# One semaphore or two for the row loads of a selective-scan kernel

### Which function is being tuned?

```python
BATCH, SEQ, D, N_STATE, LAYERS = 128, 375, 64, 64, 3     # x: (128, 375, 64) f32

def _ssm_layer(x, A_log, Dp, W_dbc, W_dt, b_dt):
    A = -jnp.exp(A_log)
    dbc = jnp.einsum('ble,ce->blc', x, W_dbc)
    delta, Bm, Cm = jnp.split(dbc, [DT_RANK, DT_RANK + N_STATE], axis=-1)
    delta = jax.nn.softplus(jnp.einsum('blr,er->ble', delta, W_dt) + b_dt)
    dA = jnp.exp(delta[..., None] * A)
    dBx = (delta * x)[..., None] * Bm[:, :, None, :]
    _, hs = jax.lax.associative_scan(combine, (dA, dBx), axis=1)   # h = dA * h + dBx
    y = jnp.einsum('blen,bln->ble', hs, Cm)
    return y + Dp * x

for i in range(LAYERS):
    x = _ssm_layer(x, ...)
    if i < LAYERS - 1:
        x = x[:, :l // 2 * 2].reshape(b, l // 2, 2, d).mean(axis=2)
h = x + attention(layernorm(x))
return h + experts(layernorm(h))
```

### What was edited?

Before, all loads of `rhs_a` count up one semaphore `a_in`, those of `rhs_u` count up `u_in`, and those of `lhs_b` count up `b_in`. Now each of the three is two semaphores, one for the loads of even units and one for those of odd units (`par` is the unit's parity). `count(g, per, c)` is `per` times the number of units before g, plus c; one load adds 16, so 4 loads of `rhs_a` make 64 for a unit and 7 loads of `rhs_u` make 112. In `store_parts`, which is called for unit g+1 while unit g is computed, the wait of before holds for the loads of every unit up to and including g. The wait of now holds for the loads of the units of the same parity, thus up to g-1, whose loads read the device buffer that the store writes. The waits of TensorE name the semaphore of their own parity. No transfer, no instruction of an engine and no order of issue changes otherwise.

```diff
         "x_in0", "x_in1", "yx_in", "xt_made", "xt_used", "d_ps", "d_done", "xd_out",
         "x_ps", "x_done", "z_ps", "z_abs", "z_done", "c_ps", "c_done", "b_ps", "b_done", "u_ps", "u_done",
         "delta", "u_made", "xp_made", "d_split", "b_split", "u_split", "d_out", "b_out", "u_out", "d_rep", "b_rep", "u_rep",
-        "a_in", "u_in", "b_in", "mix_done", "dx_full", "a_full", "carry_done", "exp_done", "scan_done",
+        "a_in0", "a_in1", "u_in0", "u_in1", "b_in0", "b_in1", "mix_done", "dx_full", "a_full", "carry_done", "exp_done", "scan_done",
         "mixed", "evac_done", "y_out")}
 
     outer, ctx = ctx, ExitStack()
@@ -266,16 +266,16 @@
                     sp.dma_start(yx[:, c, :, :, :].rearrange("t s w f -> t s (w f)"), src).then_inc(s["yx_in"], 16)
 
             def store_parts(g, par):
-                a_loads, u_loads, split = count(g, 64, 0), count(g, 112, 0), count(g, 4, 4)
+                a_loads, u_loads, split = count(g, 32, -32 * par), count(g, 56, -56 * par), count(g, 4, 4)
                 if positive(a_loads):
-                    sp.wait_ge(s["a_in"], a_loads)
+                    sp.wait_ge(s[f"a_in{par}"], a_loads)
                 sp.wait_ge(s["d_split"], split)
                 for b in range(2):
                     sp.dma_start(d_dram[par, 0, :, b].rearrange("q e t -> e q t"),
                                  parts_d[b:128:2, :, :]).then_inc(s["d_out"], 16)
                 if positive(u_loads):
-                    sp.wait_ge(s["b_in"], u_loads)
-                    sp.wait_ge(s["u_in"], u_loads)
+                    sp.wait_ge(s[f"b_in{par}"], u_loads)
+                    sp.wait_ge(s[f"u_in{par}"], u_loads)
                 sp.wait_ge(s["b_split"], split)
                 sp.dma_start(b_dram[par, 0:6].rearrange("r t s m -> t r (s m)"),
                              parts_b[:].rearrange("t b j s c n -> t (b j) (s c n)")).then_inc(s["b_out"], 16)
@@ -311,7 +311,7 @@
                 for k in range(EP):
                     src = d_dram[par].rearrange("j q b c t -> (j q b) (c t)")
                     sp.dma_start(rhs_a[par][KROWS * k:KROWS * (k + 1), k, :, :].rearrange("r c t -> r (c t)"),
-                                 src[:, QUADS * UNIT * k:QUADS * UNIT * (k + 1)]).then_inc(s["a_in"], 16)
+                                 src[:, QUADS * UNIT * k:QUADS * UNIT * (k + 1)]).then_inc(s[f"a_in{par}"], 16)
 
             def load_ub(g, par):
                 copies, u_used = count(g, 32, 32), count(g, HALVES, -HALVES)
@@ -324,15 +324,15 @@
                     if t < TP - 1:
                         at = slice(PIECES * 3 * t, PIECES * 3 * (t + 1))
                         sp.dma_start(lhs_b[par][rows, :, :, :, :].rearrange("r c q s m -> r (c q s m)"),
-                                     b_dram[par, :, at].rearrange("r t s m -> r (t s m)")).then_inc(s["b_in"], 16)
+                                     b_dram[par, :, at].rearrange("r t s m -> r (t s m)")).then_inc(s[f"b_in{par}"], 16)
                         sp.dma_start(rhs_u[par][rows, t, :, :, :, :].rearrange("r c q s e -> r (c q s e)"),
-                                     u_dram[par, :, at].rearrange("r t s e -> r (t s e)")).then_inc(s["u_in"], 16)
+                                     u_dram[par, :, at].rearrange("r t s e -> r (t s e)")).then_inc(s[f"u_in{par}"], 16)
                     else:
                         at = slice(PIECES * 3 * t, SECT)
                         sp.dma_start(lhs_b[par][rows, :, 0, :, :].rearrange("r c s m -> r c (s m)"),
-                                     b_dram[par, :, at].rearrange("r t s m -> r t (s m)")).then_inc(s["b_in"], 16)
+                                     b_dram[par, :, at].rearrange("r t s m -> r t (s m)")).then_inc(s[f"b_in{par}"], 16)
                         sp.dma_start(rhs_u[par][rows, t, :, 0, :, :].rearrange("r c s e -> r c (s e)"),
-                                     u_dram[par, :, at].rearrange("r t s e -> r t (s e)")).then_inc(s["u_in"], 16)
+                                     u_dram[par, :, at].rearrange("r t s e -> r t (s e)")).then_inc(s[f"u_in{par}"], 16)
 
             def store_xd(g):
                 layer, k = g
@@ -432,8 +432,8 @@
 
                 blk, h = i // 2, i % 2
                 if i == 0:
-                    pe.wait_ge(s["b_in"], count(g, 112, 112))
-                    pe.wait_ge(s["u_in"], count(g, 112, 112))
+                    pe.wait_ge(s[f"b_in{par}"], count(g, 56, 112 - 56 * par))
+                    pe.wait_ge(s[f"u_in{par}"], count(g, 56, 112 - 56 * par))
                 if positive(count(g, HALVES, i - 1)):
                     pe.wait_ge(s["scan_done"], count(g, HALVES, i - 1))
                 sec, c = blk // 3, blk % 3
@@ -452,7 +452,7 @@
                 layer, _ = g
                 blk, h = i // 2, i % 2
                 if i == 0:
-                    pe.wait_ge(s["a_in"], count(g, 64, 64))
+                    pe.wait_ge(s[f"a_in{par}"], count(g, 32, 64 - 32 * par))
                 for m in range(2):
                     if positive(count(g, 2 * HALVES, 2 * i + m - 1)):
                         pe.wait_ge(s["exp_done"], count(g, 2 * HALVES, 2 * i + m - 1))
```

### Where does the old version spend its time?

How to read it: one execution, slowest core, us unless ns; L and a number is a source line. 1 busy time by engine, 2 the same in 40 slices (tenths; PEclk the granted TensorE clock), 3 DMA queues, 4 the chain that set the end, 5 groups by cost and what they waited for, 6 DMA issues and landing times. The chain is left out here.

```text
span 7888.5 us, 282729 instructions
## 1 busy us (share of the span) xinstructions
PE 7045.1 (89%) x101760; PEld 6034.1 (76%) x101760; DVE 6568.7 (83%) x3888; ACT 4411.1 (56%) x10788; POOL 3113.2 (39%) x5617
## 2 busy tenths in 40 slices
PE   5999999989998999989898988999989897898998
PEld 4778787878877888778777777777877776676676
DVE  5989999989999999899888888888888887556554
ACT  3666666666666666666666665666666564222221
POOL 4334343434333433334444444444444442223322
PEclk9999999999999999999999999999999998657765
DMA  3555555555555555555545555455555553000000
GB/s 98 129 132 134 133 133 132 135 132 134 133 131 133 132 133 133 131 134 138 137 135 134 137 132 139 132 137 134 142 136 135 136 135 101 6 10 10 10 7 7
DMA packets 786980, 895.62 MB, mean 114 GB/s; under 512 B 415339, under 2 KB 706824, under 8 KB 771680
## 3 DMA queue, kind: packets, MB, share of 16 engines
q1 hardware_dynamic: 786144, 882.34, 42.5%
HBM read 704.89 MB, written 439.27 MB: 145 GB/s over the span
## 5 line engine op out<-in xcount | busy, mean ns | idle before, releaser
L613 DVE TENSOR_TENSOR_SCAN hst<-dec,psD 128x1024 f32<-128x1024 f32 x2688 | 5894.9, 2264 | 715.2 <-ACT psD L562 652.6
L445 PE MATMUL psD<-rhs_u,lhs_b 108*128 108x96 bf16 (+1 forms) x26880 | 2878.1, 295 | 559.2 <-DMA rhs_u<-u_parts_mem 242.0
L445 PEld LDWEIGHTS psD<-rhs_u,lhs_b 108*128 108x128 bf16 (+1 forms) x26880 | 2278.2, 134 | 1113.3 <-issue 600.3
L569 ACT ACTIVATE dec<-psA 128x496 f32<-128x496 f32 x5376 | 2879.7, 589 | 40.6 <-PE psA L461 10.8
L461 PE MATMUL psA<-rhs_a,w_a 72*128 72x124 bf16 x21504 | 1824.6, 228 | 1.4 <-ACT dec L569 1.0
L461 PEld LDWEIGHTS psA<-rhs_a,w_a 72*128 72x128 bf16 x21504 | 1562.7, 109 | 4.6 <-ACT dec L569 3.2
L476 PE MATMUL psY<-hst,mix 128*16 128x128 f32 x43008 | 1507.1, 280 | 2.3 <-DVE hst L613 2.3
L562 ACT ACTIVATE psD<-hst 128x32 f32<-128x32 f32 x2304 | 520.4, 226 | 1469.9 <-PE psD L445 1468.8
L476 PEld LDWEIGHTS psY<-hst,mix 128*16 128x16 f32 x43008 | 1090.7, 96 | 177.6 <-issue 17.2
L655 POOL TENSOR_TENSOR mix<-c_pad,side 128x96 f32<-128x96 f32 x896 | 284.0, 355 | 1093.9 <-PE psY L476 1092.6
L972 PEld LDWEIGHTS f_pF<-f_w_t,f_hidden 128*93 128x93 f32 x4096 | 544.2, 232 | 195.5 <-issue 195.5
(11 more groups left out here) (148 smaller groups left out, 5030.4 us busy)
## 6 DMA issues: line engine op xcount, KB each, us to landing
lhs_b<-b_parts_mem SPq DMA_DIRECT2D x1344, 135.0 KB
b_parts_mem<-b_parts_mem SPq DMA_DIRECT2D x448, 288.0 KB, 3.6
rhs_a<-d_parts_mem SPq DMA_DIRECT2D x896, 104.6 KB
rhs_u<-u_parts_mem SPq DMA_DIRECT2D x1344, 67.5 KB
b_parts_mem<-parts_b SPq DMA_DIRECT2D x224, 288.0 KB, 4.4
u_parts_mem<-u_parts_mem SPq DMA_DIRECT2D x448, 144.0 KB, 3.7
d_parts_mem<-d_parts_mem SPq DMA_DIRECT2D x448, 139.5 KB, 3.4
y_mem<-yev SPq DMA_DIRECT2D x3136, 6.0 KB
```

The costliest lines, as they stand in the source:

```text
L445: ins = mm(out[:, 1 + q:2 + q + PIECES * (T - 1):PIECES, :], lhs_b[par][0:KROWS * T, c, q, sec, :], rhs_u[par][0:KROWS * T, 0:T, c, q, sec ...
L569: a(dec[:, i % 3, m * EB:(m + 1) * EB, 1:SLOTS], psA[m][:, 0:EB * RUN].rearrange("p (e t) -> p e t", t=RUN), ACT.Exp).then_inc(s["exp_done ...
L613: nc.vector.tensor_tensor_scan(hst[:, blk % 3, h * EH:(h + 1) * EH, :].rearrange("p e t -> p (e t)"), dec[:, i % 3, :, :].rearrange("p e t ...
```

### What were the times without the change?

| | |
|---|---|
| time, median of three runs | 7855.84 us (7827.95 to 7887.8) |
| the profiled execution: its time, its span | 7890.34 us, 7888.5 us |
| TensorE busy with matmuls | 7045.1 us (89%) |
| VectorE busy | 6568.7 us (83%), 5894.9 us of it in the 2688 scans |
| ScalarE busy | 4411.1 us (56%) |
| GpSimd busy | 3113.2 us (39%) |
| DMA queue of the kernel's transfers | 882.34 MB, 42.5% of 16 engines |

### What was predicted before the run?

VectorE's scans were taken to set the pace in the layers, interrupted by waits for the carry behind TensorE's inputs. Saving 180 us of TensorE's 242.0 us row waits gave 7856 - 180 = 7676 us, 7600 to 7850 us in 8 cases of 10.

### Did it help?

The edit saved 0.95% of the run time.

The kernel after takes 7800.04 us (median of 17 runs, 7751.55 to 7835.74) against 7874.32 us of the kernel before (17 runs, 7819.17 to 7925.47). The ratio is 0.9905 with a 95% interval of 0.9879 to 0.9932: the change is worth 75 us (54 to 95), and 180 us had been forecast (from 7855.84 us, the median of the first three of those 17 runs).

What follows compares the result with a forecast made beforehand.

Steps and rivals of the forecast that it cites:

- The mechanism: SyncE's store of B parts, held by late row loads, would instead wait for GpSimd's last part, 2.1 us before the landing.
- The rival: Stores sharing DMA engines make row loads land 1 us later in 139 units: about 7995 us; slower by over 1%, chance 0.11.
- The first step that failed: TensorE's waits for rows of `rhs_u` in the layers: three quarters of 242.0 us, about 180 us, would go.
- The second step that failed: TensorE's "issue" waits in the layers, 184.4 us, were said to stay.
- the price of a late load: Mean lateness at TensorE for rows of `rhs_u`, taken as 242.0 us over 112 waits, 2.2 us each.

### Why the forecast had the direction right and the size wrong

The main cause: the loosened wait cures late row loads in layer 0 only, and most of what it frees there is taken back by stops of TensorE at the turn of its loop, while its own instructions are fetched again. With 15 of 16 mixing matmuls of layer 0 left out, so that the loop is shorter and the fetches of layer 0 stop, the same change is worth 205 us (7779.72 to 7574.73 us); in the kernel itself it is worth 75 us. The work left out is not the reason: a pair of units of layer 0 that fetches nothing took 55.86 us before and 52.28 after with that work, 55.77 and 52.27 without it. A pair is one turn of the loop, and it is said to fetch where six or more packets of the instruction queue were moved in it, against two at most in the others.

The mechanism was right in layer 0. The forecast said that SyncE's store of parts waited for the row loads of the current unit, so that one late landing made the next one late, and that afterwards GpSimd's last part would end that wait. From 300 to 3600 us SyncE waited 488.9 us for the row loads before, and 449.5 us for the parts after; TensorE's wait for `rhs_u` fell from 91.2 to 7.6 us. Put in layer 0 alone, the change gave a ratio of 0.9929, with an interval of 0.9901 to 0.9957 that holds the 0.9905 of the whole change.

The rival, that row loads would land later because stores shared the DMA engines with them, did not come: in layer 0 TensorE's wait for them nearly vanished, and in layers 1 and 2, which took 2898.3 us before and 2896.5 us after, it stayed within 6 us (103.8 to 109.3 us).

The first step that failed is the base of the sum, 180 us as three quarters of all 242.0 us that TensorE waits for row loads. One unit of layer 0 had been taken for all 224. Between 4200 and 6500 us, in layers 1 and 2, 103.8 us of that wait stood before the change and 109.3 us after. There the parts are made two half blocks later than in layer 0, and SyncE waited for GpSimd's parts already (132.1 us before, 142.1 after), and for row loads 5.2 us only, so the loosened wait ended nothing. Put in layers 1 and 2 alone, the change gave 1.000 (0.9972 to 1.0028). With the parts of layer 0 made as late as that, TensorE's wait for row loads in layer 0 did not move either, 191.8 us with the tight wait of before and 188.4 us with the loosened one.

The second step that failed is that TensorE's waits for "issue" (184.4 us, with nothing to wait for that the profile shows) were said to stay, and so entered the sum at nothing. They are a price that the change raises. In layer 0 TensorE stops for about 4 us at the turn of the loop in the pairs that fetch (4.18 us on average before, 3.56 after, and 0.10 and 0.14 in the others). Before, such a pair took 58.35 us and one without 55.86, 2.5 us apart. The stop also gives SyncE time to catch up: in the 29 pairs without a fetch TensorE then waited 1.72 us on average for the rows of the odd unit, in the 32 with one 0.00 us. So a fetch and a late load were paid for together. After, the loads are no longer late, and such a pair costs its stop in full: 57.38 against 52.28 us, 5.1 us. And 42 of 61 pairs fetched in place of 32. By these numbers the change saves 61 x 3.58 = 218 us where nothing is fetched, and pays 42 x 5.1 = 214 us in place of 32 x 2.5 = 80 us for fetches; 84 us are left over these 61 pairs, and layer 0, which has 64, ended 88 us earlier in the profile. That TensorE's wait for row loads fell by nearly the same amount in layer 0 (91.2 to 7.6 us) is chance: without fetches that row fell by 165 us, and the change was worth 205 us.

So the price of a late load was under-read too. The forecast went by TensorE's wait for row loads, 91.2 us in the stretch of layer 0, though the lateness is worth about 3.5 us a pair, some 220 us over 64 pairs. A pair that fetches hides it: with the loop shortened and no fetches, the same row read 172.1 us with the tight wait and 7.1 us with the loosened one.

The Trainium skill, "Runtime: NRT & Kernel Launch", section "Instruction fetch mechanics", says that a taken branch whose target lies outside the current window of two pages has to fetch the target page before execution goes on. The trace agrees in the place and the kind of the stop: 3.56 us without a matmul just behind the loop's turn, with packets of the instruction queue in it (14.34 MB in 875 packets of the kernel after, 16 KB each). It does not show the stop at every turn, and there the measurement decides: 29 of 61 turns before and 19 of 61 after went without one. The sums above do not use the page.

What stays open is what decides whether a pair fetches. In the profiles with the tight wait in layer 0, 32 and 35 pairs of 61 fetched; with the loosened wait, 42 and 46; with the parts of layer 0 made later, 15 and 4. The count is lower where TensorE waits more for row loads, but the last two waited alike (191.8 and 188.4 us), so that wait does not set it alone; that TensorE's waiting keeps the instructions from being fetched again is not shown. Why the change raised the count from 32 to 42 is open with it. Part of the run-to-run spread of 1% in both kernels comes from elsewhere: attention and experts alone took 1178.9 to 1237.7 us in the eight profiles. Whether the fetches have a part in it was not tried.

### What carries over to other kernels?

Price a wait by stages, and in each by what ends it: a wait that is loosened pays only where it is the last to end, and one unit of one layer does not speak for the others. A stop that recurs with the loop can hide a second one behind it; when the second is cured, the first shows its full price, so a wait row can understate what a late load costs and a gain can go back to a stop that the change never touched. When a large loop stops at its turn with "issue", count the packets of the instruction queue in iterations with and without the stop, and try a shorter loop body.

### What did the runs show of the hardware?

The same loop of TensorE, 1,790 records long for a pair of units of layer 0, was fetched anew in some iterations and not in others: 32 of 61 in the kernel before. The loops of layers 1 and 2, about 1,810 records long, were fetched anew in all 42 iterations counted. With 720 records fewer in the loop of layer 0, none of 60 iterations behind the first was, and the unchanged loop of layer 1 was fetched in 15 and in 10 of 29.

A stop for instructions cost more than its idle time: TensorE stood for 3.56 us, and the scans lost 3.08 and 2.25 us. TensorE's granted clock, matmuls' busy time and the DMA share around this stop, at 1788 us of the kernel after (the first stretch lies before it; stretch, its length, busy time with the number of matmuls, granted clock, DMA share, GB/s):

```profile
1780.00:1787.00 7.00, 6.90 (x126) 1.00 0.75 171
1788.00:1791.00 3.00, 0.00 (x0) 1.00 0.34 94
1791.00:1794.00 3.00, 2.58 (x18) 0.51 0.85 273
1794.00:1797.00 3.00, 3.00 (x41) 0.50 0.52 171
1797.00:1800.00 3.00, 3.00 (x37) 0.85 0.06 11
```

The granted clock was 1.00 (2.4 GHz) up to the end of the stop, and about 0.5 (1.2 GHz) over the next two stretches, with work. Ten matmuls of the inputs took 1.83 us there and 1.03 us before, and by the order of these times the second gap of the scans, 2.25 us, is the price of these slower matmuls; no run takes the two apart.
